# Reordering the last two turns of a four-lane TensorE kernel: result 29 ahead of convolution 31, results 30 and 31 behind it

### What does this kernel compute?

```python
x = x + mixed(x, cond, L0)      # einsum('boi,bih->boh', agg_w, x) + agg_b
x = x + grouped_conv(x, L1) + ctx + bias
x = x + mixed(x, cond, L2)
x = x + mixed(x, cond, L3)
```

### Which lines change?

Result 29 leaves convolution 30 and stands between convolutions 30 and 31. Result 30 follows convolution 31, with its banks in `aux_ps`, and result 31 follows that with its banks in `cv_ps`. Ahead of result 31, lane g passes `LAST_WAIT` - 3g rounds (none if negative) without an instruction. ScalarE copies out result 29 after it has copied out convolution 30, and result 30 after convolution 31. Of result 31, ScalarE copies out the even phases and VectorE the odd ones, and each phase is stored by a DMA of its own. No arithmetic is added or removed.

```diff
--- before.py
+++ after.py
@@ -35,6 +35,7 @@
 YBUFS = 4
 CONV_A = 18
 LAG = 3
+LAST_WAIT = 5
 
 
 N_COND, N_W0, N_B0, N_B1 = 0, B, B + NL * P, B + NL * P + NL
@@ -202,6 +203,7 @@
         x2_lo_done = sem("x2_lo_done")
         y_done = sem("y_done")
         y_out = sem("y_out")
+        last_out = sem("last_out")
 
 
         prep_ps = [cv_ps[:, 2, :], cv_ps[:, 3, :], cv_ps[:, 0, :], cv_ps[:, 1, :]]
@@ -244,6 +246,14 @@
                     sp.wait_ge(m_out, pair + 1)
                     wait(sp, m_split, 2 * PAIR * (pair - 1))
                     replicate(m_all, m_rep, m_rep_loaded, pair, phases)
+
+            def store_last(p):
+                k = HALVES * (B - 1) + p // PER
+                if p % 2 == 0:
+                    sp.wait_ge(y_out, PH * (B - 1) + p // 2 + 1)
+                else:
+                    sp.wait_ge(last_out, p // 2 + 1)
+                sp.dma_start(out[B - 1, :, p, :], y_all[:, k % YBUFS, p % PER]).then_inc(stored[k % YBUFS], DMA)
 
             def store(n, h):
                 k = HALVES * n + h
@@ -275,17 +285,21 @@
             sp.wait_ge(bias_out, 2)
             replicate_m(0, range(PH))
             load(3)
-            for n in range(B + 2):
+            for n in range(B):
                 part = range(PER * (n % 2), PER * (n % 2 + 1))
                 replicate_a0(n // 2 + 2, part)
                 replicate_m(n // 2 + 1, part)
                 if n + 4 < B:
                     load(n + 4)
-                if 0 <= n - 1 < B:
+                if 0 <= n - 1 < B - 1:
                     store(n - 1, 0)
                     store(n - 1, 1)
+            for p in range(PH):
+                store_last(p)
             for j in range(YBUFS):
-                sp.wait_ge(stored[j], DMA * (HALVES * B // YBUFS))
+
+                parts = HALVES * B // YBUFS + (j in [(HALVES * (B - 1) + h) % YBUFS for h in range(HALVES)])
+                sp.wait_ge(stored[j], DMA * parts)
 
         @block.tensor
         def _(pe):
@@ -405,19 +419,23 @@
                             mm.then_inc(conv_done, 1)
                         yield
 
+            def out_bank(n, p):
+                return (cv_ps if n == B - 1 else aux_ps)[:, p, :]
+
             def out_steps(n, p):
 
                 pe.wait_ge(m_split, 2 * (n + 1))
                 pe.wait_ge(x2_lo_done, PH * (n + 1))
 
+
                 if n + 2 < B:
                     pe.wait_ge(x1_lo_done, PH * (n + 2) + p + 1)
-                else:
+                elif n + 2 == B:
                     pe.wait_ge(y_out, PH * (n - 1) + p + 1)
                 i, steps = 0, 3 * G
                 for g in range(G):
                     for w, a in ((m_hi, x2_hi), (m_lo, x2_hi), (m_hi, x2_lo)):
-                        mm = pe.matmul(aux_ps[:, p, :], w[n % 2][rows(p), g, :], a[n % 2][rows(p), g, :],
+                        mm = pe.matmul(out_bank(n, p), w[n % 2][rows(p), g, :], a[n % 2][rows(p), g, :],
                                        start=(i == 0), stop=(i == steps - 1))
                         i += 1
                         if i == steps:
@@ -428,15 +446,19 @@
 
                 for _ in range(LAG * g):
                     yield
-                for n in range(B):
-                    if n + 1 < B:
-                        yield from layer0_steps(n + 1, g)
+                for n in range(B - 1):
+                    yield from layer0_steps(n + 1, g)
                     conv = conv_steps(n, g)
-                    if 0 < n < B - 1:
+                    if 0 < n < B - 2:
                         yield from itertools.islice(conv, CONV_A)
                         yield from out_steps(n - 1, g)
                     yield from conv
+
+                yield from out_steps(B - 3, g)
+                yield from conv_steps(B - 1, g)
                 yield from out_steps(B - 2, g)
+                for _ in range(LAST_WAIT - LAG * g):
+                    yield
                 yield from out_steps(B - 1, g)
 
             def in_turn(quads):
@@ -520,13 +542,14 @@
                     nc.scalar.activation(x2_hi[n % 2][:, g, :], cv_ps[:, g, :], ACT.Identity,
                                          bias=d_all[:, n, g:g + 1]).then_inc(x2_hi_done, 1)
 
-            def evacuate_y(n):
-                for p in range(PH):
+            def evacuate_y(n, phases=range(PH)):
+                for p in phases:
                     k = HALVES * n + p // PER
                     if p % PER == 0:
                         wait(act, stored[k % YBUFS], DMA * (k // YBUFS))
                     act.wait_ge(y_done, PH * n + p + 1)
-                    nc.scalar.activation(y_all[:, k % YBUFS, p % PER, :], aux_ps[:, p, :], ACT.Identity,
+                    bank = cv_ps if n == B - 1 else aux_ps
+                    nc.scalar.activation(y_all[:, k % YBUFS, p % PER, :], bank[:, p, :], ACT.Identity,
                                          bias=e_all[:, n:n + 1]).then_inc(y_out, 1)
 
             split_mix_hi(1)
@@ -540,15 +563,18 @@
                 nc.scalar.activation(m_all[:, PAIR * m:PAIR * (m + 1), :].rearrange("p n m -> p (n m)"),
                                      prep_ps[m % RING][:, 0:PAIR * P], ACT.Identity).then_inc(m_out, 1)
             act.wait_ge(e_out, 1)
-            for n in range(B + 1):
+            for n in range(B):
                 if 0 < n:
                     x2_out(n - 1)
                 if n + 1 < B:
                     x1_out(n + 1)
-                if 0 < n < B - 1:
+                if 0 < n < B - 2:
                     evacuate_y(n - 1)
+            evacuate_y(B - 3)
+            x2_out(B - 1)
             evacuate_y(B - 2)
-            evacuate_y(B - 1)
+
+            evacuate_y(B - 1, range(0, PH, 2))
 
         @block.gpsimd
         def _(pool):
@@ -745,6 +771,12 @@
                 if n + 2 < B:
                     split_x(n + 2, 0)
                     split_x(n + 2, 1)
+            for p in range(1, PH, 2):
+                k = HALVES * (B - 1) + p // PER
+                dve.wait_ge(stored[k % YBUFS], DMA * (k // YBUFS))
+                dve.wait_ge(y_done, PH * (B - 1) + p + 1)
+                nc.vector.tensor_scalar(y_all[:, k % YBUFS, p % PER, :], cv_ps[:, p, :], e_all[:, B - 1:B], None,
+                                        ALU.add).then_inc(last_out, 1)
 
 
 _INS = ["x", "net", "b2", "consts", "mix", "bias", "conv", "c_weight", "w3"]
```

### Where does the old version spend its time?

How to read it: one execution, slowest core, us unless ns; L and a number is a source line. 1 busy time by engine, 2 the same in 40 slices (tenths; PEclk the granted TensorE clock), 3 DMA queues, 4 the chain that set the end, 5 groups by cost and what they waited for, 6 DMA issues and landing times.

```text
span 520.6 us, 18047 instructions
## 1 busy us (share of the span) xinstructions
PE 498.5 (96%) x7896; PEld 481.1 (92%) x7896; DVE 339.2 (65%) x428; ACT 278.1 (53%) x416; POOL 163.0 (31%) x151
## 2 busy tenths in 40 slices
PE   3999999999999999999999999999999999999586
PEld 3778899999999999999999999999999999999374
DVE  3697668787676767676768777676666666764220
ACT  4405356655566665555555655566666555555233
POOL 3672416142341506060513224150606060512000
PEclk9999999999999999999999999999999999999685
DMA  8414445646565666655566466666666656571003
GB/s 272 178 51 127 127 123 176 224 112 204 157 186 190 197 201 198 201 195 151 159 192 205 142 199 204 200 198 201 201 197 200 183 178 189 168 268 74 32 17 145
DMA packets 56336, 88.79 MB, mean 171 GB/s; under 512 B 9906, under 2 KB 43066, under 8 KB 52290
## 3 DMA queue, kind: packets, MB, share of 16 engines
q1 hardware_dynamic: 56258, 87.63, 54.0%
HBM read 37.26 MB, written 33.55 MB: 136 GB/s over the span
## 4 chain that ended last, share of the span: by engine, by line
PE 93%; DVE 3%; ACT 2%; DMA 1%; issue 0%; SPq 0%; ACTq 0%
PE cv_ps L401 52%; PE aux_ps L420 19%; PE aux_ps L382 17%; PE cv_ps L341 3%; PE cv_ps L353 1%; DMA m_all<-in_mix_dram 1%; DVE x_lo L645 1%; DVE x_lo L665 1%; ACT x_hi L520 1%; ACT y_all L529 1%; ACT x_hi L514 0%; DVE y_all L638 0%; DVE att L685 0%; PE aux_ps L474 0%; PE aux_ps L319 0%
## 5 line engine op out<-in xcount | busy, mean ns | idle before, releaser
L401 PE MATMUL cv_ps<-x_hi,conv_hi 32*128 32x512 f32 x1536 | 318.1, 393 | 5.6 <-DVE x_lo L665 5.6
L401 PE MATMUL cv_ps<-x_hi,conv_lo 32*128 32x512 f32 x1536 | 317.6, 395 | 0.0
L401 PE MATMUL cv_ps<-x_lo,conv_hi 32*128 32x512 f32 x1536 | 317.3, 394 | 0.0
L401 PEld LDWEIGHTS cv_ps<-x_hi,conv_hi 32*128 32x128 f32 x1536 | 194.4, 185 | 8.8 <-issue 7.8
L401 PEld LDWEIGHTS cv_ps<-x_lo,conv_hi 32*128 32x128 f32 x1536 | 193.5, 185 | 1.0
L401 PEld LDWEIGHTS cv_ps<-x_hi,conv_lo 32*128 32x128 f32 x1536 | 192.5, 185 | 0.8
L665 DVE SCALAR_TENSOR_TENSOR x_lo<-cv_ps,d_all,x_hi 128x512 fp32r<-128x512 f32 x128 | 91.7, 751 | 141.8 <-ACT x_hi L520 141.6
L529 ACT ACTIVATE y_all<-aux_ps,e_all 128x512 f32<-128x512 f32 x128 | 86.3, 688 | 136.4 <-PE aux_ps L420 134.4
L520 ACT ACTIVATE x_hi<-cv_ps,d_all 128x512 fp32r<-128x512 f32 x128 | 88.2, 689 | 64.8 <-PE cv_ps L401 63.5
L420 PE MATMUL aux_ps<-x_hi,m_hi 32*128 32x512 f32 x512 | 117.6, 397 | 2.6 <-ACT y_all L529 1.7
L420 PE MATMUL aux_ps<-x_hi,m_lo 32*128 32x512 f32 x512 | 116.5, 397 | 0.0
(11 more groups left out here) (93 smaller groups left out, 512.8 us busy)
## 6 DMA issues: line engine op xcount, KB each, us to landing
out_dram<-y_all SPq DMA_DIRECT2D x64, 512.0 KB, 7.6
x_sb<-in_x_dram SPq DMA_DIRECT2D x31, 1024.0 KB, 6.9
a_rep<-a_all SPq DMA_DIRECT2D x256, 32.0 KB, 5.0
m_rep<-m_all SPq DMA_DIRECT2D x256, 32.0 KB, 2.4
m_all<-in_mix_dram SPq DMA_DIRECT2D x3, 512.0 KB, 7.7
x_sb<-in_x_dram SPq DMA_DIRECT2D x2, 512.0 KB, 8.2
conv_f<-in_conv_dram SPq DMA_DIRECT2D x1, 768.0 KB, 11.2
m_rep<-in_w_dram SPq DMA_DIRECT2D x1, 512.0 KB
```

Of the source, the lines that this page charges most:

```text
L401: mm = pe.matmul(cv_ps[:, g, :], w[rows(g), j, :], a[n % 2][rows(g), q, s:s + T], start=(i == 0), stop=(i == steps - 1))
```

### How long did it take before?

| | |
|---|---|
| time, median of 3 runs | 522.58 us (521.8 to 525.06) |
| the profiled execution | 522.39 us, span 520.6 us |
| TensorE busy | 498.5 us, 96% of the span, 7896 matmuls |
| VectorE, ScalarE, GpSimd busy | 65%, 53%, 31% of the span |
| granted TensorE clock, mean | 0.977 |
| chain that ended last | TensorE 93%, VectorE 3%, ScalarE 2%, DMA 1% |
| PE busy tenths, 40 slices of 13 us | `3999999999999999999999999999999999999586` |
| PEclk tenths, 40 slices | `9999999999999999999999999999999999999685` |

### What did the forecast say?

TensorE bounds the kernel. Convolution 30 ends 2.75 us earlier, 81 rounds follow to 497.6 (498.3 with stalls); copy 0.7 and store up to 2.6 end the span at 501.5 to 502; plus 1.8 gives near 504 us, range 501 to 508.

### Did it help?

New time over old: 0.9679, so faster.

The changed kernel took 506.04 us against 523.81 us for the kernel before, medians of 4 runs each: ratio 0.9679, 95% interval 0.9632 to 0.9726. Its profiled execution took 504.41 us, with a span of 502.6 us.

A forecast was written before the change was run, and what follows sets the result against it.

The forecast's parts named there:

- The pace of the matmuls: Steady stretch: 489 matmuls in 28.0 us, so a round of four, one per lane, takes 0.229 us.
- The size of the loss: Lane 0's end of convolution 30 to last matmul: 35.0 us against 15.8 us for 69 rounds; 19.2 us waits and low clock.
- The margin ahead of result 31: Behind convolution 31: 17 rounds, 3.9 us, just cover emptying its four banks, 3.84 us; margin 0.1 us.
- Had the margin failed: Results 30 and 31: clock falls as before, some 3 to 5 us return, time 508 us; no separate chance given.
- Behind the last matmul: Kernel's end: last copy 0.7 us, half-size store no longer than a whole one's 2.6 us; span ends at 501.5 to 502.

### Why was the prediction right?

It forecast 504 us, 3.6% less; measured were 506.04 us and 3.2% less.

**The main cause: two places in the last turn where TensorE stood still, and the low clock that followed, are gone: from lane 0's end of convolution 30 to the last matmul the kernel before took 35.0 us, and the changed kernel does the same work in 16.2 (11.12 + 7.85 us, less 2.78 for the 12 rounds of result 29, which stood ahead of it before).** The first place, between convolutions 30 and 31 (the first joint), was filled with result 29; the second, behind convolution 31 (the second joint), went with other banks and a later start for result 31. Before, convolution 31 needed each of its banks emptied by ScalarE and VectorE right after convolution 30 had filled it, and since all lanes share one in-order stream, each of the four waits stopped all lanes. Result 31 then waited 0.9 us for the last output of convolution 31 and, in three lanes, 1.7 us in all for ScalarE to empty the bank that result 30 had just filled. From lane 0's end of convolution 30 to its end of convolution 31 the kernel before took 18.85 us for 36 rounds of matmuls; the changed kernel takes 11.12 us for 48. From there to the last matmul it took 16.15 us, now 7.85. With result 29 alone moved between the convolutions the kernel took 512.29 us against 522.35; with only the second joint changed 517.32 us. In the traces the first joint gives 10.5 us by itself and the second 8.2, and together they make up the 18.8 us of the whole change but for 0.1. In the medians they give 10.1 and 5.0 us. The second change has several parts, other banks for result 31, copies shared with VectorE, passed rounds and stores by phase; only the passed rounds and the stores were tried apart, and what the banks and the shared copies give by themselves was not shown.

**The pace of the matmuls: right.** A round of four was taken at 0.229 us from the steady stretch; 48 rounds took 11.12 us, 0.232 us each, at clock 1.00. The last matmul was forecast to end at 497.6 us, 498.3 with small stalls; it ended at 498.14, nearly all of the 0.5 us from 81 rounds at this slower pace.

**The size of the loss: right.** The prediction set the 35.0 us from lane 0's end of convolution 30 to the last matmul against 69 rounds, and called the surplus of 19.2 us waits and low clock. The changed kernel got 18.8 us of it back. It did not split the surplus. With the waits of the first joint filled with matmuls that nobody reads, the clock stayed at 1.00 and that stretch fell from 18.85 to 15.50 us, so 3.35 us was low clock; the second stretch, with unchanged instructions, happened to run at 1.00 in that execution and took 12.45 us instead of 16.15, so 3.7 us there. About 7 of the 18.8 us was clock, the rest waiting, by one execution. The low level in those stretches is 0.50, that is 1.2 of 2.4 GHz, and it came after bursts of 1.0 us of matmuls between waits of 1.6 us:

```profile
484.40:486.00 1.60, 0.18 (x1) 0.00 (x0) 0.75 (x1) 0.69 (x1) 0.00 (x0) 1.00 0.00 0
486.00:487.70 1.70, 1.66 (x13) 1.23 (x13) 0.00 (x0) 0.00 (x0) 0.00 (x0) 0.51 0.00 0
```

These are two neighbouring stretches of the kernel before (length, busy us of TensorE's matmuls with their number, weight loads, VectorE, ScalarE, GpSimd, granted clock, DMA share, GB/s): the 13 matmuls between two waits took 0.98 us ahead of the fall and 1.66 us behind it. The Trainium skill's page "TensorE: Matmul & The Clock Gate", section "A second HAM failure mode: psum-queue depth-cycling", tells of a kernel whose short idle times between groups of matmuls, as it cycles through PSUM banks, let the clock swing between half and full rate. This case's trace agrees: 1.00, then 0.51 after two such waits.

**The margin ahead of result 31: right, but all used up, and the price of missing it not seen.** The prediction had the four banks emptied 3.84 us after lane 0's end of convolution 31 and the first matmul of result 31 due at 3.9 us. In the changed kernel VectorE ended at 491.01 + 2.95 = 493.96 us, 3.67 us after lane 0 had ended convolution 31 at 490.29, and that matmul came at 494.10, 3.81 us after it; the profile counts no idle time before it. From the timeline (start, length, engine, line, what, idle time before):

```profile
491.01 2.95 DVE L691 SCALAR_TENSOR_TENSOR x_lo<-cv_ps,d_all,x_hi 128x512 fp32r<-128x512 f32 x4 [8.17 <-ACT x_hi L542]
...
493.84 0.40 PE L438 MATMUL aux_ps<-x_hi,m_lo 32*128 32x512 f32 x2
494.10 0.59 PE L438 MATMUL cv_ps<-x_hi,m_hi 32*128 32x512 f32 x2
...
494.42 0.50 PE L438 MATMUL cv_ps<-x_hi,m_lo 32*128 32x512 f32 x2
```

The 0.14 us between VectorE's end and the matmul is also what the kernel before had where TensorE did wait (483.28 to 483.42 us), and rounds start 0.26 and 0.32 us apart here instead of 0.23. So the margin was used up, at a cost of some 0.1 us.

Had the margin failed, the prediction said without a working, 3 to 5 us would return with the low clock. Without the passed rounds the margin does fail: one wait of 1.0 us, clock still 1.00 in the one execution traced, the last matmul 0.9 us later and the end of the kernel 0.43 us later, both counted from lane 0's end of convolution 31. Since the low clock comes in some executions only, this one does not rule the larger price out.

**Behind the last matmul: mis-sized.** The prediction put the last copy at 0.7 us and the store at no more than the 2.6 us that one of twice its size had taken, 3.3 us in all, which should have made this part shorter than the 3.80 us of before. It took 4.46 us. The last copy and the stores of result 31:

```profile
498.25 0.75 DVE L778 TENSOR_SCALAR y_all<-cv_ps,e_all 128x512 f32<-128x512 f32 x1 [0.20 <-PE cv_ps L438]
L256 SPq DMA_DIRECT2D out_dram<-y_all x4: 332/440/455, 497.9 to 499.3; - x4
```

From the last matmul (498.14 us) to the end of VectorE's copy (499.00) it is 0.86 us. The last store is issued at 499.27, right behind the issue of the one before it, which took until 499.22; it lands 2.8 us after that, and the span ends 0.5 us later. In the kernel before the same steps took 0.72, 0.03, 2.6 and 0.5 us. So the sum left out two terms, the 0.5 us behind the landing, which the 3.80 us of before contain, and 0.24 us in the line of issues; and VectorE's copy took 0.14 us and the store, though of half the size, some 0.25 us more than in the kernel before. The four stores of result 31, 1 MB in all, are issued within 1.4 us and share the DMA engines. The DMA share and rate in 40 slices, first the kernel before from 512 us to its end, where three stores lie apart:

```profile
DMA  7999980000000000999997000000049998940000
GB/s 324 457 400 457 419 362 19 0 0 0 0 0 0 0 0 19 457 419 457 400 381 305 0 0 0 0 0 0 0 191 400 457 419 362 457 153 0 0 0 0
```

and the changed kernel from 494 us to its end, where the two stores of result 30 lie apart and the four of result 31 run together, from 498.7 us to 501.4:

```profile
DMA  0000006998991099999800899999999999500000
GB/s 0 0 0 0 0 0 286 457 419 362 457 419 38 0 438 438 419 419 400 324 0 0 352 362 419 419 381 410 353 371 391 391 419 400 210 0 0 0 0 0
```

Storing the last batch in two halves instead of four phases left 4.30 us behind the last matmul: the line of issues is gone there, but the last half took 2.9 us to land, so the number of the stores matters by 0.2 us at most. The Trainium skill's page "Trainium Kernel Development and Optimization", section "Key Constraints", says that DMAs share the same 16 engines whichever queue issues them; the trace has them at 0.9 or more in 11 of the 12 full slices of this last burst. Issuing the stores from several queues was not tried.

**Of the 2 us between forecast and median, 1.6 us is scatter between runs.** The profiled execution, 504.41 us, was the fastest of the four; the others took 505.52 to 506.97 us. The part ahead of the change differs between executions by some microseconds with the same instructions: in the kernel without the passed rounds, which differs only behind this point, lane 0 ended convolution 31 at 488.06 us, in the changed kernel at 490.29, and all of that stood already at ScalarE's first copy of layer 0, at 41.90 and 44.13 us. In the kernel before this copy began at 44.02 us; that the two profiled executions reach it alike, and so the forecast lies within 0.4 us of the changed kernel's, is luck. The kernel with only the second joint changed gained 5.0 us in its times where the stretches of the traces give 7.5; its profiled execution lost 3.6 us ahead of them, in a wait of 1.8 us for GpSimd and the low clock behind it, and what its other executions lost is open.

### What carries over to other kernels?

In a stream that one in-order engine executes for several lanes, look at the turn where the regular filler runs out: count its rounds at the steady pace, and what it takes beyond that is what a reordering can win, low clock included. Put finished but movable work into the gap, and give the last product banks that are free by then, so that neither a copy nor a store stands between matmuls. When the work at the end gets denser, price the stores behind it as a queue, not one by one, with the line of their issues and the time from the last landing to the end.

### What did the runs show of the hardware that was not expected?

- The same instructions and waits can bring the low clock in one execution and not in another. At the second joint the mean granted clock was 0.68 in the kernel before and 0.69 with only the first joint changed, but 1.00 behind the first joint filled with unread matmuls. The stretch then took 16.15, 15.64 and 12.45 us. Runs of one kernel show it too: of 19 runs of the kernel before, four had a mean granted clock of 0.984 to 0.991 and took 518.92 to 519.82 us; the other 15 had 0.970 to 0.978 and took 519.92 to 524.46 us.
- A single wait can be enough: with only the second joint changed, TensorE waited once for 1.8 us in a full stretch, and the ten microseconds around that wait ran at a mean granted clock of 0.83:

```profile
420.00:430.00 10.00, 8.25 (x112) 7.02 (x110) 4.50 (x6) 5.06 (x8) 5.05 (x6) 0.83 0.51 136
```

- TensorE was busy 96% of the span before and 97% after, while 18 us went: the kernel before counted 10.7 us of that as busy (498.5 against 487.8 us), in part because matmuls last longer at clock 0.50: 13 of them took 1.66 us there and 0.98 us at 1.00. The Trainium skill's page "Trainium Kernel Development and Optimization", section "Performance Expectations", calls matmul busy time a bad metric of how close a kernel is to the roofline; this case agrees, with 96% against 97%.
- 112 matmuls that nobody reads made the kernel faster, 519.05 against 522.35 us (ratio 0.9954, 0.9916 to 0.9992).
